# Two gated edge passes of a graph network: the edge MLP's inner layer in two halves on 128 partitions, weight products on alternating row halves, three and two groups ahead

## The chip, the cores and the metric

The kernel runs on one core of a Trainium2 chip. The metric is the device time of one execution in microseconds (us). Engines are named as in the profile: PE (TensorE), PEld (its weight loads), DVE (VectorE), ACT (ScalarE), POOL (GpSimd) and SP (SyncE, which here only issues DMAs).

## The reference, cut to what matters

Four graph layers run over 3,125 nodes and 103,125 edges in float32. Layers 0 and 2 have an MLP for each edge, whose outputs gate products of gathered node rows; these are then summed by target node. Layer 0:

```python
hid = jax.nn.silu(edge_scalars @ fc_w1 * _inv(R))        # R = 64, hidden 64
w = hid @ fc_w2 * _inv(FC_HID)                           # 224 numbers for each edge
es = h_s[edge_src]
ev = h_v[edge_src]
m_s1 = w1 * es * e0
...
agg_s = jax.ops.segment_sum(mid_s, edge_dst, num_segments=n) * inv_nn
agg_v = jax.ops.segment_sum(mid_v, edge_dst, num_segments=n) * inv_nn
```

Layer 2 is of the same form with 8 scalars for each edge (`edge_scalars @ fcW1`, 8 to 64) and 192 weights. Layer 1 has no MLP, layer 3 is an attention over edges; the change doesn't touch them.

## The kernel before

The edges, sorted by target node, are padded to 204 groups of 512, four tiles of 128 edges each. Function `edge_sums` is called twice, for layer 0 ("pass 0", names with e0) and layer 2 ("pass 2", e2). Layer 1's pass, `plain_sums`, stands between them ("the plain pass"); it gathers rows by the same four POOL instructions a group (line 753).

For one group k, `edge_sums` does this:

- SP loads the group's edge scalars, transposed, into one half of `attr` (line 531): 64 or 8 partitions by 512.
- PE multiplies them by the first MLP layer into a bank, the *hidden product* (line 587): 64 or 8 rows of the array, 512 columns. Output columns are padded from 64 to 96.
- ACT applies Silu and writes `hid` (line 566), 64 partitions by 512.
- PE multiplies, for each of the four tiles, 64 rows of `hid` by the second MLP layer, the *weight products* (line 594): 224 or 192 columns each, two tiles to a bank.
- ACT copies the group's source indices (line 560), and POOL issues four indirect DMAs that gather node rows (line 546).
- DVE compares target indices with a window (`eq`, line 641), spreads this to one-hots times the edge vector (`hot`, line 645), and multiplies the weights by the gathered rows (`ps`, `pv`, lines 652 and 656).
- PE sums the products into the window by matmuls with the one-hots, the *sums* (lines 607, 609, 612), all on 128 rows.
- DVE adds the window's sums to the accumulators (line 673).

The order of the work is written out by hand: each engine has a `step` that is called once for each group, and `at(d)` in it is the group d places ahead. The engines meet through counting semaphores. A wait on `k.done` is for group k itself, on `back2` for the group two before it (the buffers are double), on `back4` for the group four before it. PE's step before:

```python
if at(2):
    hidden(at(2))
if at(1):
    edge_weights(at(1))
if at(0):
    sums(at(0))
```

ACT's step before is `indices(at(2))`, then `hidden(at(0))`. DVE's step is the products of the next group, then the additions of the one before; it is not changed, nor is POOL's. The copy of the indices of group k waits for DVE's products of group k-4, the last readers of its row buffer. A loop turn holds four groups, since buffers are named by the group's number modulo 2 or 4.

Of the kernel before, what the change touches and what calls it, by code (L numbers as in the profile page):

```python
# [21 lines left out]
ACT = mybir.ActivationFunctionType  # L22
# [3 lines left out]
P = 128  # L26
# [4 lines left out]
GE = 512  # L31
TG = GE // P
# [21 lines left out]
class Core:  # L54
# [6 lines left out]
    def sb(self, name, shape, dt=F32, ctx=None):  # L61
        return (ctx or self.ctx).enter_context(self.nc.sbuf_tensor(name, shape, dt))
# [111 lines left out]
def weights_first(core, w, ins):  # L174


    put, loads, scales = weight_lists()
    w.post0 = core.sb("w_post0", [P, 9, 96])
    w.pre0 = core.sb("w_pre0", [P, 2, 192])
    w.fc0 = core.sb("w_fc0", [64, 1, 64 + 224])  # L180
    put_pre(put, w.pre0, ins["L0_gnn_lin1_ws"], ins["L0_gnn_sc_ws"], ins["L0_gnn_lin1_wv"], ins["L0_gnn_sc_wv"])
    put(w.fc0, 0, 0, 0, ins["L0_gnn_fc_w1"])
    put(w.fc0, 0, 0, 64, ins["L0_gnn_fc_w2"])

    ls, lv = ins["L0_gnn_lin2_ws"], ins["L0_gnn_lin2_wv"]
    cs, cv = 1 / 32 / math.sqrt(96), 1 / 32 / math.sqrt(128)
    put(w.post0, 0, 0, 0, ls[0:64, :], cs)
    for d in range(3):
        put(w.post0, 1, 32 * d, 0, ls[64:96, :], cs * INV3)
        put(w.post0, 2 + d, 64, 32 * d, lv[0:64, :], cv)  # L190
        put(w.post0, 5, 32 * d, 32 * d, lv[64:96, :], cv)
    for (d, j, k), sign in CROSS.items():
        put(w.post0, 6 + k, 32 * j, 32 * d, lv[96:128, :], cv * INV2 * sign)

    return [w.post0, w.pre0], loads, scales


def put_pre(put, pre, lin_s, sc_s, lin_v, sc_v):
# [8 lines left out]
def weights_later(core, w, ins):  # L207

    put, loads, scales = weight_lists()
    w.post1 = core.sb("w_post1", [P, 13, 96])  # L210
    w.post2 = core.sb("w_post2", [P, 6, 96])
    w.pre2 = core.sb("w_pre2", [P, 2, 192])
    w.fc2 = core.sb("w_fc2", [64, 1, 64 + 192])
    put_pre(put, w.pre2, ins["L2_gnn_W1_s"], ins["L2_gnn_W_sc_s"], ins["L2_gnn_W1_v"], ins["L2_gnn_W_sc_v"])
    put(w.fc2, 0, 0, 0, ins["L2_gnn_fcW1"])
    put(w.fc2, 0, 0, 64, ins["L2_gnn_fcW2"])


    c0, c1 = 1 / math.sqrt(96), math.sqrt(3 / 128)
    put(w.post1, 0, 0, 0, ins["L1_gnn_W1"], c0)  # L220
    for d in range(3):
        put(w.post1, 1 + d, 0, 32 * d, ins["L1_gnn_W3"], c1 * INV3)
        put(w.post1, 4, 32 * d, 32 * d, ins["L1_gnn_W4"], c1 * INV3)
        put(w.post1, 5 + d, 32 * d, 0, ins["L1_gnn_W2"], c0 * INV3)
        put(w.post1, 12, 32 * d, 32 * d, ins["L1_gnn_Wv"], 1 / math.sqrt(32))
    for (d, j, k), sign in CROSS.items():
        put(w.post1, 8 + k, 32 * j, 32 * d, ins["L1_gnn_W5"], c1 * INV6 * sign)
    put(w.post1, 11, 0, 0, ins["L1_gnn_Ws"], 1 / 8)


    ls, lv, la = ins["L2_gnn_W2_s"], ins["L2_gnn_W2_v"], ins["L2_gnn_W3"]
    cs = 1 / 8 / math.sqrt(10) / math.sqrt(96)
    put(w.post2, 0, 0, 0, ls[0:64, :], cs)
    put(w.post2, 0, 0, 64, la[0:64, :], cs * 0.1)
    for d in range(3):
        put(w.post2, 1, 32 * d, 0, ls[64:96, :], cs * INV3)
        put(w.post2, 1, 32 * d, 64, la[64:96, :], cs * INV3 * 0.1)
        put(w.post2, 2 + d, 64, 32 * d, lv[0:64, :], cs)
        put(w.post2, 5, 32 * d, 32 * d, lv[64:96, :], cs)
    return [w.post1, w.post2, w.pre2], loads, scales  # L240


def prepare(core, t, ins):
# [243 lines left out]
def edge_sums(core, t, name, acc, mlp):  # L487
# [8 lines left out]
    nc = core.nc  # L496
    names = ["attr_used", "indices_ready", "turns", "hidden_ready", "weights_ready", "sums_ready", "eq_ready", "products_ready", "added"]
    S = {n: core.sem(f"{name}_{n}") for n in names}
    attr_in = [core.sem(f"{name}_attr_loaded{h}") for h in range(2)]
    rows_in = [core.gpsimd_dma_sem(f"{name}_rows_gathered{h}") for h in range(4)]  # L500
    s_zero, s_win = core.sem(f"{name}_zeroed"), core.sem(f"{name}_windows")
    kinds = mlp.kinds
    with ExitStack() as ctx:
        sb = lambda n, s, d=F32: core.sb(f"{name}_{n}", s, d, ctx)
# [3 lines left out]
        hot = sb("hot", [P, 2, TG, 4, WIN])  # L508
        iota = sb("iota", [P, WIN])
        win = sb("win", [1, NG], I32)  # L510
        attr = sb("attr", [mlp.rin, 2, GE])
        hid = sb("hid", [64, 2, GE])
        ps = sb("prod_s", [P, 2, TG, 128])
        pv = sb("prod_v", [P, 2, TG, kinds, 96])
        block = ctx.enter_context(nc.Block())
# [4 lines left out]
        def passes(eng, step, ahead=0, behind=0):  # L520
            count = eng.value_load(t.passes[0:1, 0:1], min_val=1, max_val=NBIN)
            with eng.Fori(0, count) as p:
                run(eng, step, ahead, behind, base=eng.snap(p * IT))

        @block.sync
        def _(sp):
            def step(at):
                k = at(0)

                sp.wait_ge(S["attr_used"], k.back2)  # L530
                sp.dma_start(attr[:, k.h2, :], mlp.attrT[:, k.span(GE)]).then_inc(attr_in[k.h2], 16)

            passes(sp, step)

        @block.gpsimd
# [16 lines left out]
        @block.scalar  # L552
        def _(act):
            act.sem_inc(S["indices_ready"], CREDIT)
            act.sem_inc(S["hidden_ready"], CREDIT)

            def indices(k):

                act.wait_ge(S["products_ready"], k.back4)
                nc.scalar.copy(idx[:, k.h4, :], t.srcI[:, k.span(TG)]).then_inc(S["indices_ready"], 1)  # L560

            def hidden(k):
                act.wait_ge(S["attr_used"], k.done)

                act.wait_ge(S["weights_ready"], k.back2)
                nc.scalar.activation(hid[:, k.h2, :], hid_ps[k.h2][0:64, :], ACT.Silu,  # L566
                                     scale=mlp.scale).then_inc(S["hidden_ready"], 1)

            def step(at):
                if at(2):  # L570
                    indices(at(2))
                if at(0):
                    hidden(at(0))

            passes(act, step, ahead=2)

        @block.tensor
        def _(pe):
            pe.sem_inc(S["sums_ready"], CREDIT)
            pe.sem_inc(S["attr_used"], CREDIT)  # L580
            pe.sem_inc(S["weights_ready"], CREDIT)

            def hidden(k):
                pe.wait_ge(attr_in[k.h2], k.landed2(1))
                pe.wait_ge(S["hidden_ready"], k.back2)

                nc.tensor.matmul(hid_ps[k.h2][0:96, :], mlp.w[0:mlp.rin, 0, 0:96], attr[:, k.h2, :], start=True,  # L587
                                 stop=True).then_inc(S["attr_used"], 1)

            def edge_weights(k):  # L590
                pe.wait_ge(S["hidden_ready"], k.done)
                pe.wait_ge(S["products_ready"], k.back2)
                for j in range(TG):
                    last = nc.tensor.matmul(  # L594
                        w_ps[k.h2][j // 2][:, mlp.width * (j % 2):mlp.width * (j % 2 + 1)],
                        hid[:, k.h2, j * P:(j + 1) * P], mlp.w[:, 0, 64:64 + mlp.width], start=True, stop=True)
                last.then_inc(S["weights_ready"], 1)

            def sums(k):
                o = sum_ps[k.h2]  # L600
                pe.wait_ge(S["products_ready"], k.done)

                pe.wait_ge(S["added"], k.back2)
                for j in range(TG):
                    first, end = j == 0, j == TG - 1
                    hots = hot[:, k.h2, j, :, :].rearrange("p k w -> p (k w)")
                    nc.tensor.matmul(o[:, 0:4 * WIN], ps[:, k.h2, j, :], hots, start=first, stop=end,  # L607
                                     skip_group_check=True)
                    nc.tensor.matmul(o[0:96, 4 * WIN:5 * WIN], pv[:, k.h2, j, 0, :], hots[:, 0:WIN],  # L609
                                     start=False, stop=end, skip_group_check=True)  # L610
                    for q in range(1, kinds):
                        last = nc.tensor.matmul(o[0:96, (2 + 3 * q) * WIN:(5 + 3 * q) * WIN],  # L612
                                                pv[:, k.h2, j, q, :], hots[:, WIN:4 * WIN], start=False,
                                                stop=end, skip_group_check=True)
                last.then_inc(S["sums_ready"], 1)

            def step(at):
                if at(2):
                    hidden(at(2))
                if at(1):  # L620
                    edge_weights(at(1))
                if at(0):
                    sums(at(0))

            passes(pe, step, ahead=2)

        @block.vector
        def _(dve):
            for a in acc.halves[0]:
                nc.vector.memset(a, 0.0).then_inc(s_zero, 1)  # L630
            nc.vector.tensor_copy(iota[:], t.iotaW[:]).then_inc(s_win, 1)
# [1827 lines left out]
```

## Time and profile before

| | us |
|---|---|
| median of 3 runs | 7737.99 |
| lowest, highest | 7734.60, 7782.77 |
| the profiled execution | 7774.22 |
| its span, first to last instruction | 7772.5 |
| first and last gather of pass 0, starts | 159.9, 1315.7 |
| first and last gather of the plain pass, starts | 1579.5, 2650.8 |
| first and last gather of pass 2, starts | 2918.6, 4481.6 |

The profile is of one execution on the chip. Times in its rows are us from the start of the span. A float32 matmul of the program stands there as two instructions, each with its own weight load. Matmuls are pipelined and their ends are modelled, so that a start is surer than an end: a piece of PE's work is measured here from its first start to the start of the next piece. "PEclk" is the granted clock of TensorE: 1.00 is 2.4 GHz, 0.50 is 1.2 GHz, and a number between them is a mean over a stretch that has both.

### The profile page before, as it was taken

What the parts mean: (1) busy time and instruction counts of PE and PEld (TensorE: products, weight loads), DVE (VectorE), ACT (ScalarE), POOL (GpSimd) and SP (SyncE); (2) the same over time, 40 slices, a digit from 0 to 9 for tenths busy, and PEclk for the clock granted to TensorE, in tenths of its full rate; (3) what the DMA queues carried; (4) which work ended last, traced back from release to release, by engine and by line L of the source; (5) the groups of instructions that cost most, each with busy time, mean ns of one, the idle gap of its engine ahead of it and who ended that gap; (6) DMA issues with size and microseconds to landing.
All of it is one profiled execution on the core that took longest, in us unless ns stands there. A gap on an engine that the chain in (4) does not pass through costs nothing. (4 is left out here: it accounts for less than half of the span.)

```text
span 7772.5 us, 147724 instructions
## 1 busy us (share of the span) xinstructions
PE 6464.7 (83%) x38765; PEld 4809.2 (62%) x38765; DVE 5193.4 (67%) x18794; ACT 2522.2 (32%) x5779; POOL 4040.0 (52%) x4115
## 2 busy tenths in 40 slices
PE   4999999645555569999999965959999999999764
PEld 3888888244444437877878742427666666666553
DVE  4777777665555434454545457958888888888676
ACT  1222222100000001111111114737777777777300
POOL 2766665077777405444544400017777777777400
PEclk8999999666666656666666675559999999999898
DMA  1333332022222201111111110024444444444353
GB/s 55 83 80 80 80 80 63 11 56 62 62 62 63 41 11 48 44 45 44 45 43 45 44 30 25 1 45 132 130 130 130 129 130 130 130 130 130 107 144 99
DMA packets 335374, 582.43 MB, mean 75 GB/s; under 512 B 95419, under 2 KB 162616, under 8 KB 335202
## 3 DMA queue, kind: packets, MB, share of 16 engines
q0 software_dynamic: 183040, 362.91, 17.3%
q1 hardware_dynamic: 152290, 219.04, 10.1%
q8 instruction: 15, 0.25, 0.0%
q14 instruction: 29, 0.24, 0.0%
HBM read 510.05 MB, written 71.52 MB: 75 GB/s over the span
## 5 line engine op out<-in xcount | busy, mean ns | idle before, releaser
L546 POOL DMA_INDIRECT e_rows<-table_dram,e_idx x1632 | 1586.4, 972 | 1141.7 <-ACT e_idx L560 676.5
L1952 PE MATMUL bank<-x_w,x_hid 128*128 128x128 f32 x6528 | 949.7, 289 | 5.8 <-ACT x_hid L2001 5.8
L753 POOL DMA_INDIRECT e_rows<-table_dram,e_idx x816 | 824.0, 1010 | 248.4 <-issue 246.3
L1901 POOL DMA_INDIRECT message_rows_dram<-x_row,x_pidx x816 | 802.8, 984 | 264.5 <-issue 245.9
L1893 POOL DMA_INDIRECT x_y<-flow_table_dram,x_idx x816 | 785.2, 962 | 268.7 <-issue 205.7
L612 PE MATMUL bank<-e_hot,e_prod_v 128*96 128x96 f32 x4896 | 924.6, 304 | 0.0
L652 DVE TENSOR_TENSOR e_prod_s<-bank,e_rows 128x128 f32<-128x128 f32 x1632 | 462.0, 283 | 686.9 <-PE bank L594 672.1
L607 PE MATMUL bank<-e_hot,e_prod_s 128*128 128x128 f32 x3264 | 892.1, 364 | 0.6 <-DVE l_acc_x L673 0.6
L594 PEld LDWEIGHTS bank<-w_fc,e_hid 64*128 64x128 f32 x3264 | 669.6, 218 | 354.2 <-issue 330.5
L796 PE MATMUL bank<-e_rows,e_hot 128*128 128x160 f32 x1632 | 438.9, 439 | 516.3 <-DMA e_rows<-table_dram,e_idx 251.5
L1952 PEld LDWEIGHTS bank<-x_w,x_hid 128*128 128x128 f32 x6528 | 793.8, 192 | 104.2 <-ACT x_hid L2001 6.2
L594 PE MATMUL bank<-w_fc,e_hid 64*128 64x224 f32 (+1 forms) x3264 | 786.3, 389 | 17.1 <-ACT e_hid L566 17.1
L607 PEld LDWEIGHTS bank<-e_hot,e_prod_s 128*128 128x128 f32 x3264 | 650.6, 247 | 122.0 <-issue 122.0
L796 PEld LDWEIGHTS bank<-e_rows,e_hot 128*128 128x128 f32 x1632 | 369.0, 288 | 554.3 <-issue 280.6
L612 PEld LDWEIGHTS bank<-e_hot,e_prod_v 128*96 128x96 f32 x4896 | 675.8, 197 | 0.0
L656 DVE TENSOR_TENSOR e_prod_v<-bank,e_rows 128x288 f32<-128x288 f32 (+1 forms) x1632 | 647.9, 397 | 0.0
L1940 PE MATMUL bank<-x_w1b,x_scaled 128*128 128x256 f32 x1632 | 568.0, 430 | 87.7 <-DMA x_mask<-mask_rows_dram 57.3
L609 PEld LDWEIGHTS bank<-e_hot,e_prod_v 128*96 128x96 f32 x3264 | 595.6, 213 | 0.0
L2001 ACT ACTIVATE x_hid<-bank,x_gb 128x512 f32<-128x512 f32 x816 | 568.3, 776 | 46.7 <-PE bank L1929 46.7
L587 PE MATMUL bank<-e_attr,w_fc 64*96 64x512 f32 (+1 forms) x816 | 531.8, 737 | 22.9 <-DMA e_attr<-in_attr64T 12.2
L609 PE MATMUL bank<-e_hot,e_prod_v 128*96 128x32 f32 x3264 | 549.7, 256 | 0.0
L566 ACT ACTIVATE e_hid<-bank 64x512 f32<-64x512 f32 x408 | 241.1, 591 | 801.8 <-PE bank L587 801.2
(364 smaller groups left out, 10539.5 us busy)
## 6 DMA issues: line engine op xcount, KB each, us to landing
a_row<-message_rows_dram SPq DMA_DIRECT2D x204, 264.0 KB, 2.7
x_ea<-in_attr64T SPq DMA_DIRECT2D x408, 128.0 KB
x_scaled<-attn_rows_dram SPq DMA_DIRECT2D x408, 128.0 KB
e_rows<-table_dram,e_idx POOLq DMA_INDIRECT x2448, 2.6
e_attr<-in_attr64T SPq DMA_DIRECT2D x204, 128.0 KB
x_y<-flow_table_dram,x_idx POOLq DMA_INDIRECT x816
message_rows_dram<-x_row,x_pidx POOLq DMA_INDIRECT x816
g_row<-low_rows_dram SPq DMA_DIRECT2D x408, 1.0 KB
```

Source lines behind the costliest of these rows:

```text
L546: nc.gpsimd.indirect_dma_start(rows[:, k.h4, j, :], None, t.table, bass.IndirectOffsetOnAxis(ap=idx[:, k.h4, j:j + 1], axis=0)).then_inc(r ...
L594: last = nc.tensor.matmul(w_ps[k.h2][j // 2][:, mlp.width * (j % 2):mlp.width * (j % 2 + 1)], hid[:, k.h2, j * P:(j + 1) * P], mlp.w[:, 0, ...
L607: nc.tensor.matmul(o[:, 0:4 * WIN], ps[:, k.h2, j, :], hots, start=first, stop=end, skip_group_check=True)
L609: nc.tensor.matmul(o[0:96, 4 * WIN:5 * WIN], pv[:, k.h2, j, 0, :], hots[:, 0:WIN], start=False, stop=end, skip_group_check=True)
L612: last = nc.tensor.matmul(o[0:96, (2 + 3 * q) * WIN:(5 + 3 * q) * WIN], pv[:, k.h2, j, q, :], hots[:, WIN:4 * WIN], start=False, stop=end, ...
L656: last = nc.vector.tensor_tensor(pv[:, k.h2, j, :, :].rearrange("p q (i c) -> p q i c", i=3), w[:, 128:128 + 32 * kinds].rearrange("p (q c ...
L753: nc.gpsimd.indirect_dma_start(rows[:, k.h4, j, :], None, t.table, bass.IndirectOffsetOnAxis(ap=idx[:, k.h4, j:j + 1], axis=0)).then_inc(r ...
L796: last = nc.tensor.matmul(sum_ps[k.h2][:, 0:D], hot[:, k.h4, j, :, :].rearrange("p k w -> p (k w)"), rows[:, k.h4, j, :], start=j == 0, st ...
L1893: nc.gpsimd.indirect_dma_start(y[:, k.h4, j, :], None, a.table, bass.IndirectOffsetOnAxis(ap=idx[:, k.h4, j:j + 1], axis=0)).then_inc(rows ...
L1901: nc.gpsimd.indirect_dma_start(a.rows, bass.IndirectOffsetOnAxis(ap=pidx[:, k.h2, j:j + 1], axis=0), row[:, k.h2, j, :], None).then_inc(se ...
L1952: nc.tensor.matmul(o[:, s * O:(s + 1) * O], hid[:, s, c, e], w2[:, s, c, :], start=(j % 2 == 0 and s == 0 and c == 0), stop=False, skip_gr ...
L2001: last = nc.scalar.activation(hid[:, s, c, :], t_ps[c][:, :], ACT.Relu, scale=gb[:, s, c, 0:1], bias=gb[:, s, c, 1:2])
```

## The change

The weights of the MLP's first layer now stand twice on the diagonal of a 128 x 128 block, and those of its second layer twice, on partitions 0 to 63 and 64 to 127. A group's 512 columns of scalars come in two halves of 256, one on partitions 0 onward, the other on 64 onward, by two DMAs. The hidden product has 128 rows and 256 columns, also in pass 2, where 112 of its 128 rows are zeros. The Silu has 128 partitions by 256. The weight products take tiles in the order 0, 2, 1, 3, which stand on the lower, the upper, the lower and the upper 64 rows, and the two row halves write to different banks. PE runs the hidden product three groups ahead of the sums and the weight products two. ACT computes the Silu of the next group, then copies the indices of this one; a Silu of a spare column stands before the loop.

```diff
-    w.fc0 = core.sb("w_fc0", [64, 1, 64 + 224])
+    w.fc0 = core.sb("w_fc0", [P, 1, P + 224])
...
-    put(w.fc0, 0, 0, 0, ins["L0_gnn_fc_w1"])
-    put(w.fc0, 0, 0, 64, ins["L0_gnn_fc_w2"])
+    put_both_halves(put, w.fc0, ins["L0_gnn_fc_w1"], ins["L0_gnn_fc_w2"])
...
+def put_both_halves(put, fc, w1, w2):
+
+    for h in range(2):
+        put(fc, 0, 64 * h, 64 * h, w1)
+        put(fc, 0, 64 * h, P, w2)
...
-        attr = sb("attr", [mlp.rin, 2, GE])
-        hid = sb("hid", [64, 2, GE])
+        attr = sb("attr", [P, 2, GE // 2])
+        hid = sb("hid", [P, 2, GE // 2])
+        spare = sb("spare", [P, 2])
...
-                sp.dma_start(attr[:, k.h2, :], mlp.attrT[:, k.span(GE)]).then_inc(attr_in[k.h2], 16)
-
+                for h in range(2):
+                    sp.dma_start(attr[64 * h:64 * h + mlp.rin, k.h2, :],
+                                 mlp.attrT[:, k.span(GE, h * GE // 2, GE // 2)]).then_inc(attr_in[k.h2], 16)
+
+            sp.wait_ge(s_attr, 1)
             passes(sp, step)
...
-                nc.scalar.activation(hid[:, k.h2, :], hid_ps[k.h2][0:64, :], ACT.Silu,
+                nc.scalar.activation(hid[:, k.h2, :], hid_ps[k.h2][:, 0:GE // 2], ACT.Silu,
                                      scale=mlp.scale).then_inc(S["hidden_ready"], 1)
 
             def step(at):
-                if at(2):
-                    indices(at(2))
+                if at(1):
+                    hidden(at(1))
                 if at(0):
-                    hidden(at(0))
-
-            passes(act, step, ahead=2)
+                    indices(at(0))
+
+            act.wait_ge(s_spare, 1)
+            nc.scalar.activation(spare[:, 1:2], spare[:, 0:1], ACT.Silu)
+            passes(act, step, ahead=1)
...
-                nc.tensor.matmul(hid_ps[k.h2][0:96, :], mlp.w[0:mlp.rin, 0, 0:96], attr[:, k.h2, :], start=True,
+                nc.tensor.matmul(hid_ps[k.h2][:, 0:GE // 2], mlp.w[:, 0, 0:P], attr[:, k.h2, :], start=True,
                                  stop=True).then_inc(S["attr_used"], 1)
...
-                for j in range(TG):
-                    last = nc.tensor.matmul(
-                        w_ps[k.h2][j // 2][:, mlp.width * (j % 2):mlp.width * (j % 2 + 1)],
-                        hid[:, k.h2, j * P:(j + 1) * P], mlp.w[:, 0, 64:64 + mlp.width], start=True, stop=True)
+                for j in range(2):
+                    for h in range(2):
+                        half = slice(64 * h, 64 * h + 64)
+                        last = nc.tensor.matmul(
+                            w_ps[k.h2][h][:, mlp.width * j:mlp.width * (j + 1)],
+                            hid[half, k.h2, j * P:(j + 1) * P], mlp.w[half, 0, P:P + mlp.width], start=True, stop=True)
...
             def step(at):
+                if at(3):
+                    hidden(at(3))
                 if at(2):
-                    hidden(at(2))
-                if at(1):
-                    edge_weights(at(1))
+                    edge_weights(at(2))
                 if at(0):
                     sums(at(0))
 
-            passes(pe, step, ahead=2)
+            passes(pe, step, ahead=3)
...
         def _(dve):
+            nc.vector.memset(attr[:], 0.0).then_inc(s_attr, 1)
+            nc.vector.memset(spare[:], 0.0).then_inc(s_spare, 1)
```

On PE, at the start of pass 0, ahead of its loop and in the loop's first group, before the change (L587 is the hidden product, L594 the weight products, L607 the first of the sums; bank0 and bank1 are for hidden products, bank2 to bank5 for weights, bank6 and bank7 for sums):

```order
L587 MATMUL bank0<-e0_attr,w_fc0 96x512
L585 REGISTER_ALU
L587 MATMUL bank1<-e0_attr,w_fc0 96x512
L591 REGISTER_ALU
L594 MATMUL bank2<-w_fc0,e0_hid 128x224 x2
L594 MATMUL bank3<-w_fc0,e0_hid 128x224 x2
L153 UNCONDITIONAL_BRANCH
L153 ISA
L585 ISA
L587 MATMUL bank0<-e0_attr,w_fc0 96x512
```

The same place after the change (L599 is the hidden product, L608 the weight products):

```order
L599 MATMUL bank1<-e0_attr,w_fc0 128x256
L603 REGISTER_ALU
L608 MATMUL bank2<-w_fc0,e0_hid 128x224
L608 MATMUL bank3<-w_fc0,e0_hid 128x224
L608 MATMUL bank2<-w_fc0,e0_hid 128x224
L608 MATMUL bank3<-w_fc0,e0_hid 128x224
L596 ISA
L599 MATMUL bank0<-e0_attr,w_fc0 128x256
L603 REGISTER_ALU
L608 MATMUL bank4<-w_fc0,e0_hid 128x224
L608 MATMUL bank5<-w_fc0,e0_hid 128x224
```

Ahead of the loop there were two hidden products and one group of weights; now a third hidden product and a second group of weights stand there, so that in the loop each comes one group earlier against the sums. Within a group the weights go bank2, bank3, bank2, bank3 instead of twice the one and twice the other.

On ACT, pass 0, the first two groups of a loop turn before the change (L560 copies indices, L566 is the Silu):

```order
L560 ISA [waits e0_products_ready]
L560 ACT_TABLE_LOAD
L560 COPY e0_idx<-src_idx 128x4
L563 REGISTER_ALU
L566 ACT_TABLE_LOAD [waits e0_weights_ready]
L566 ACTIVATE e0_hid<-bank0 64x512 [waits e0_attr_used]
L559 REGISTER_ALU
L560 ISA [waits e0_products_ready]
L560 COPY e0_idx<-src_idx 128x4
L563 REGISTER_ALU
L566 ACTIVATE e0_hid<-bank1 64x512 [waits e0_weights_ready,e0_attr_used]
```

The same place after it (L576 is the Silu, L570 copies indices):

```order
L575 REGISTER_ALU [waits e0_attr_used]
L576 ACTIVATE e0_hid<-bank1 128x256 [waits e0_weights_ready]
L569 REGISTER_ALU
L570 ISA [waits e0_products_ready]
L570 COPY e0_idx<-src_idx 128x4
L573 REGISTER_ALU
L575 REGISTER_ALU [waits e0_attr_used]
L576 ACTIVATE e0_hid<-bank0 128x256 [waits e0_weights_ready]
```

The Silu, which waits for PE's hidden product, now stands ahead of the copy of the indices, and the turn holds no table load any more.

## Rows read from the trace of the kernel before

**Rows 1.** Busy time by stretch, pass 0, then pass 2; columns named in the first line.

```profile
core 0: us, PE busy (x) PEld busy (x) DVE busy (x) ACT busy (x) POOL busy (x), PEclk, DMA share, GB/s
200.00:1300.00 1100.00, 1100.00 (x8060) 928.45 (x8059) 856.73 (x3260) 273.52 (x480) 758.42 (x773) 1.00 0.31 81
3000.00:4450.00 1450.00, 1450.00 (x6317) 1160.06 (x6315) 727.03 (x2974) 265.90 (x465) 715.52 (x744) 0.62 0.18 44
```

**Rows 2.** POOL's gathers of passes 0, 2, plain; ns min/median/max, first and last start us.

```profile
L546 POOL DMA_INDIRECT e_rows<-table_dram,e_idx x816: 940/946/1367, 159.9 to 1315.7; - x164
...
L546 POOL DMA_INDIRECT e_rows<-table_dram,e_idx x816: 940/946/1248, 2918.6 to 4481.6; - x164
...
DMA to landing us min/median/max: 2.5/2.6/5.2
...
L753 POOL DMA_INDIRECT e_rows<-table_dram,e_idx x816: 942/946/1470, 1579.5 to 2650.8; - x164
```

**Rows 3.** Who waited for whom, 3000 to 4450: us in total, times, longest.

```profile
POOL e_rows L546 <- ACT e_idx L560: 535.6, 155, 5.9
...
DVE e_prod_s L652 <- PE bank L594: 426.5, 186, 3.7
```

**Rows 4.** Timeline of PE, pass 0: start us, us, line, operation, shape, count.

```profile
1010.11 0.49 PE L607 MATMUL bank<-e_hot,e_prod_s 128*128 128x128 f32 x2
...
1013.30 1.09 PE L587 MATMUL bank<-e_attr,w_fc 64*96 64x512 f32 x2
1014.24 1.67 PE L594 MATMUL bank<-w_fc,e_hid 64*128 64x224 f32 x8
1015.84 0.49 PE L607 MATMUL bank<-e_hot,e_prod_s 128*128 128x128 f32 x2
```

**Rows 5.** Timeline of PE, pass 2, at full and at half clock.

```profile
3605.11 1.09 PE L587 MATMUL bank<-e_attr,w_fc 8*96 8x512 f32 x2
3606.13 1.56 PE L594 MATMUL bank<-w_fc,e_hid 64*128 64x192 f32 x8
...
3616.48 0.79 PE L607 MATMUL bank<-e_hot,e_prod_s 128*128 128x128 f32 x2
...
3621.20 2.02 PE L587 MATMUL bank<-e_attr,w_fc 8*96 8x512 f32 x2
3623.15 2.93 PE L594 MATMUL bank<-w_fc,e_hid 64*128 64x192 f32 x8
3626.00 0.79 PE L607 MATMUL bank<-e_hot,e_prod_s 128*128 128x128 f32 x2
...
3638.59 0.61 PE L612 MATMUL bank<-e_hot,e_prod_v 128*96 128x96 f32 x2
```

**Rows 6.** Busy time by stretch, pass 2, around changes of the clock; columns as in Rows 1.

```profile
3605.10:3608.40 3.30, 3.30 (x18) 2.29 (x18) 1.55 (x5) 0.59 (x1) 2.39 (x3) 1.00 0.21 55
3608.50:3639.00 30.50, 30.50 (x115) 24.00 (x114) 14.01 (x60) 5.11 (x9) 12.50 (x14) 0.50 0.16 38
3639.10:3642.50 3.40, 3.40 (x19) 2.30 (x19) 1.02 (x3) 0.59 (x1) 2.49 (x4) 1.00 0.19 53
```

**Rows 7.** Timeline of DVE, pass 0, one group; brackets: idle before, and releaser.

```profile
1004.58 0.29 DVE L652 TENSOR_TENSOR e_prod_s<-bank,e_rows 128x128 f32<-128x128 f32 x1 [1.14 <-PE bank L594]
...
1006.84 0.43 DVE L673 TENSOR_TENSOR l_acc_a<-l_acc_a,bank 64x32 f32 x2
...
1008.67 0.69 DVE L645 TENSOR_TENSOR e_hot<-e_eq,edge_vec 128x512 f32<-128x512 f32 x1 [0.26 <-DVE e_eq L641]
```

**Rows 8.** Timeline of ACT, pass 2, at the start of a loop turn.

```profile
3628.29 1.28 ACT L560 ACT_TABLE_LOAD   x1 [4.45 <-DVE e_prod_v L656]
3629.59 0.19 ACT L560 COPY e_idx<-src_idx 128x4 int32 x1
...
3632.78 0.59 ACT L566 ACTIVATE e_hid<-bank 64x512 f32<-64x512 f32 x1 [1.70 <-PE bank L587]
```

**Rows 9.** Timeline of POOL at the same place.

```profile
3630.59 0.94 POOL L546 DMA_INDIRECT e_rows<-table_dram,e_idx  x1 [5.94 <-ACT e_idx L560]
3631.83 1.06 POOL L546 DMA_INDIRECT e_rows<-table_dram,e_idx  x1 [0.30 <-issue]
```

More of the change, by code:

```diff
@@ L193, in weights_first @@
         put(w.post0, 6 + k, 32 * j, 32 * d, lv[96:128, :], cv * INV2 * sign)
-    return [w.post0, w.pre0], loads, scales
+    return [w.post0, w.pre0, w.fc0], loads, scales
+def put_both_halves(put, fc, w1, w2):
+    for h in range(2):
+        put(fc, 0, 64 * h, 64 * h, w1)
+        put(fc, 0, 64 * h, P, w2)
 def put_pre(put, pre, lin_s, sc_s, lin_v, sc_v):
@@ L212, in weights_later @@
     w.pre2 = core.sb("w_pre2", [P, 2, 192])
-    w.fc2 = core.sb("w_fc2", [64, 1, 64 + 192])
+    w.fc2 = core.sb("w_fc2", [P, 1, P + 192])
     put_pre(put, w.pre2, ins["L2_gnn_W1_s"], ins["L2_gnn_W_sc_s"], ins["L2_gnn_W1_v"], ins["L2_gnn_W_sc_v"])
-    put(w.fc2, 0, 0, 0, ins["L2_gnn_fcW1"])
-    put(w.fc2, 0, 0, 64, ins["L2_gnn_fcW2"])
+    put_both_halves(put, w.fc2, ins["L2_gnn_fcW1"], ins["L2_gnn_fcW2"])
     c0, c1 = 1 / math.sqrt(96), math.sqrt(3 / 128)
@@ L239, in weights_later @@
         put(w.post2, 5, 32 * d, 32 * d, lv[64:96, :], cs)
-    return [w.post1, w.post2, w.pre2], loads, scales
+    return [w.post1, w.post2, w.pre2, w.fc2], loads, scales
 def prepare(core, t, ins):
@@ L501, in edge_sums @@
     s_zero, s_win = core.sem(f"{name}_zeroed"), core.sem(f"{name}_windows")
+    s_attr, s_spare = core.sem(f"{name}_attr_zeroed"), core.sem(f"{name}_spare_zeroed")
     kinds = mlp.kinds
@@ L583, in hidden @@
             def hidden(k):
-                pe.wait_ge(attr_in[k.h2], k.landed2(1))
+                pe.wait_ge(attr_in[k.h2], k.landed2(2))
                 pe.wait_ge(S["hidden_ready"], k.back2)
-                nc.tensor.matmul(hid_ps[k.h2][0:96, :], mlp.w[0:mlp.rin, 0, 0:96], attr[:, k.h2, :], start=True,
+                nc.tensor.matmul(hid_ps[k.h2][:, 0:GE // 2], mlp.w[:, 0, 0:P], attr[:, k.h2, :], start=True,
                                  stop=True).then_inc(S["attr_used"], 1)
```

## The prediction

> **What bounds the kernel now.** I read the page's clock line first, then the busy time of each engine in the two gated passes, the starts of POOL's gathers, the waits, and a piece of PE's timeline from each pass. Pass 0 is the first gated edge pass, pass 2 the second; between them lies the plain pass, which the change doesn't touch. A group is 512 edges, 204 groups a pass.
>
> In both passes PE is busy for the whole stretch, but pass 0 has a granted clock of 1.00 (2.4 GHz) and pass 2 one of 0.62, a mixture of 1.2 and 2.4 GHz [rows 1]. That PE sets the pace follows from the starts of the gathers, four to a group [rows 2]: 815 steps take 1155.8 us in pass 0 (5.67 us a group) and 1563.0 us in pass 2 (7.67), while the same POOL instruction in the plain pass takes 1071.3 us (5.26), where POOL hardly waits for anybody. So POOL could give 5.26 in both gated passes. DVE and POOL wait meanwhile [rows 3]: in pass 2 POOL waits 535.6 us of 1450 for ACT's copies of the indices, which wait for products, which wait for PE's weight products.
>
> PE's group in pass 0 [rows 4]: sums 1010.11 to 1013.30, 3.19 us; hidden product 0.94; weight products 1.60; together 5.73, with nothing between. In pass 2 at half clock [rows 5]: sums 4.72, hidden 1.95, weights 2.85, together 9.52, again without a hole.
>
> Pass 2 does less work than pass 0 and is slower, so its clock is the larger prize. What PE did around the changes [rows 6]: from 3605.1 to 3608.4 the clock was 1.00; PE ran the hidden product on 8 rows [rows 5], then the weight products on 64, and the clock was 0.50 for the next 30 us. The short full stretches begin behind a run of sums on 128 rows, as at 3639 [rows 5], and end behind the 8-row product and the weights. In pass 0, where the hidden product has 64 rows, the clock never fell between 200 and 1300 [rows 1].
>
> **The change, part by part.**
>
> *Hidden product.* 128 rows by 256 columns instead of 64 (or 8) by 512. Half the columns, so at best 0.47 of 0.94 us; no gain at all is the other end. I take 0.55: half, and some for weights of 128 columns instead of 96. Saves 0.4 us a group at full clock, 0.9 at half.
>
> *Weight products.* As many products of the same size, but neighbours use different row halves of the array and different banks. No row here has two neighbours on different rows. The bounds are half the time, 0.80, and all of it, 1.60; I take 1.2, as near to one end as to the other. "TensorE: Matmul & The Clock Gate" (Trainium skill, Part 3, row tiling) says that products in different row groups run side by side and that weights load under a running product only where the row group differs. No run yet shows it; by the rule 0.80 holds and pass 0 is POOL's at 5.26, by the row of 1.60 PE sets 5.34, 16 us more over the pass.
>
> *PE in sum, pass 0:* 3.19 + 0.55 + 1.2 = 4.94 us, with ends 4.46 and 5.73. That is under POOL's 5.26: PE stops being the bound.
>
> *What is late next.* DVE's group without waits [rows 7]: products 1004.58 to 1006.84, 2.26; additions, comparison and one-hots to 1009.36, 2.52; in sum 4.78, under 5.26 too. POOL is next, at 5.26 from the plain pass. If its gathers ran at their median, 0.946 + 0.30 between two [rows 2, 9], it would be 4.98; that is the low end.
>
> *Order and depth.* Hidden runs 3 groups ahead of the sums and weights 2. Since DVE's products of a group now find weights one step older, the 426.5 us of 1450 that DVE waits for weights in pass 2 [rows 3] should vanish, and the like in pass 0; this is no gain by itself where PE had no hole. But ACT now has the Silu of group s+1 ahead of the indices of group s. That Silu waits for a hidden product which stands behind the sums of s-3 on PE. Behind the waiting Silu queue the index copies, and POOL waits for them. The ring is: products of s-3 done, weights 0.80 to 1.60, sums 3.19, hidden 0.47 to 0.94, Silu at most 0.59 (the 512-column one [rows 8]), copy 0.19, three gather steps of 1.31 and a landing of 2.6 [rows 2], products 2.26: 14.0 to 15.3, with some 0.5 for handing over 14.5 to 15.8, for three groups: 4.8 to 5.3 a group. It stands beside POOL's 5.26 and doesn't pass it by more than 0.04, but it is the tightest cover here.
>
> *ACT tables.* Before, each loop turn of four groups loads two tables of 1.28 us [rows 8], once holding POOL for 5.94 us [rows 9]. With Silu loaded ahead and first in the turn they are gone. Their cover in pass 0 was PE; in pass 2 they delay gathers that are early again two groups later. I give them no gain of their own.
>
> *DMA and setup.* Two half loads of attributes instead of one on SP's queue, which issues nothing else in the pass; zeroing of attributes, one Silu and four small weight loads, once. Charged 2 us a pass, against 0 to 5.
>
> *Pass 2.* At full clock PE needs less than in pass 0 (one product per tile fewer), and POOL's 5.26 holds. At half clock: sums 4.72, hidden 0.98 to 1.95, weights 1.43 to 2.85: 7.13 to 9.52; I take 8.1. Which clock? The 8-row product, the one thing that pass 2 had before each fall and pass 0 had not, is gone: the new one uses all 128 rows (padded with zeros), for half the time. Against it stands that PE will wait some 1.4 us a group. I take 5% of the groups at half clock: 0.95 x 5.26 + 0.05 x 8.1 = 5.40.
>
> **The sum.** 815 steps are 203.75 groups. Pass 0: 1155.8 - 1071.3 = 84.5 saved. Pass 2: 1563.0 - 203.75 x 5.40 = 1563 - 1100 = 463 saved. Setup -4. Together 543.5. The profiled execution took 7774.2, so 7230.7; the median of the runs, 7738.0, is 36.2 under it, so 7194.5, say 7195 us.
>
> Low end: both passes at 4.98 a group (1015), 140 + 548 - 4 = 684 saved: 7055. High end: nothing in pass 0, 30% of pass 2 at half clock (6.11, 1245): 318 saved: 7420.
>
> **Rivals.**
>
> *The clock of pass 2 still alternates.* For it: PE now waits in every group, and the falls of before came with weights and waits too [rows 6]. Against: the 8-row product is gone. At half and half 6.68 us a group, 1361; saved 84.5 + 202 - 4 = 282: 7455.
>
> *The new order on ACT binds.* A gather landing is mostly 2.6 us but was as long as 5.2 [rows 2]. If that were usual, the ring is 18.4 for three groups, 6.1 each: pass 0 1250, 94 lost, pass 2 1250, 313 won: about 7525.
>
> *The halves don't run side by side.* Pass 0 at 5.34, 1088, and half clock at 8.65 in 5% of pass 2: 68 + 457 - 4 = 521 saved: 7217. It lies in the range and changes little; I count it with the forecast.
>
> *The clock falls in both passes: slower.* PE is never without work in pass 0 now, and afterwards it waits in every group. Half clock stretches PE's pieces by 1.91 (hidden 1.02 to 1.95 [rows 5]): 4.94 becomes 9.45, 1925 us for pass 0, 770 lost; pass 2 at 8.1, 1650, loses 87. All at half clock that is 857 + 4 lost; all at full clock 572 gained; so from four tenths of the groups at half clock the change loses. At six tenths: about 290 lost, 8030. Against it: the clock of pass 0 is 1.00 with 64-row products for 2.54 of 5.73 us, and after the change fewer rows lie idle. "TensorE: Matmul & The Clock Gate" (Trainium skill, Part 1) ties the clock to how busy the engine has lately been, which would count the new waits against the change. The trace agrees only in part: in pass 2 PE was busy 1450.00 of 1450.00 us at a clock of 0.62.
>
> *No change,* because some wait that I don't see takes PE's place at the old pace: 7738.
>
> **How the numbers follow.** Forecast, with or without the halves side by side, 0.76; alternating clock 0.13; order on ACT 0.04; no change 0.03; clock falls in both 0.04. The time is the forecast's, 7195; from 7055 to 7420 it leaves out under 2 in 10. A measurement of this kernel tells about 1% from no change. Faster 0.93, same 0.03, slower 0.04.
>
> **What would show it right or wrong.** Right: gather starts of 5.2 to 5.4 us a group in both passes; POOL's waits mostly "issue"; PE with holes ahead of the weight products; clock 1.00 in pass 0 and over 0.9 in pass 2; two table loads for the gated passes' Silu instead of one or more a turn; hidden near 0.55; weights near 0.80 or 1.60, which settles the overlap. Wrong: a clock under 0.8 in either pass; POOL waiting for ACT in every group while ACT waits for the hidden product; PE busy throughout; DVE waiting for rows while POOL waits too.

## The result, and the profile after

The changed kernel takes 7183.52 us, the median of 4 runs (7176.8 to 7189.7). The kernel before took 7754.09, the median of the 4 runs that were compared with it. The ratio is 0.9261 [0.9225, 0.9297]: 7.4% faster. The profiled execution took 7184.55 against 7774.22, so 589.7 us are to be found.

They lie in the two gated passes. The changed kernel's gathers, in pass 0, in pass 2, and in the plain pass (count, ns min/median/max, first and last start in us):

```profile
L556 POOL DMA_INDIRECT e_rows<-table_dram,e_idx x816: 940/946/1461, 160.5 to 1231.8; - x164
...
L556 POOL DMA_INDIRECT e_rows<-table_dram,e_idx x816: 940/946/1430, 2833.5 to 3892.7; - x164
...
L769 POOL DMA_INDIRECT e_rows<-table_dram,e_idx x816: 942/946/1471, 1492.9 to 2565.8; - x164
```

| | before [rows 2] | after | saved | predicted |
|---|---|---|---|---|
| pass 0, 815 steps | 1155.8 | 1071.3, 5.26 a group | 84.5 | 84.5 |
| pass 2, 815 steps | 1563.0 | 1059.2, 5.20 a group | 503.8 | 463 |
| all the rest | | | 1.4 | -4 |
| sum | | | 589.7 | 543.5 |

Busy time by stretch, pass 0, then pass 2 (columns as in [rows 1]):

```profile
200.00:1200.00 1000.00, 905.95 (x7982) 772.76 (x7981) 849.70 (x3232) 88.42 (x380) 735.92 (x760) 0.99 0.31 87
...
2800.00:3900.00 1100.00, 832.04 (x6932) 692.56 (x6931) 810.30 (x3289) 96.54 (x410) 812.67 (x818) 0.97 0.25 65
```

PE no longer fills either stretch (906 of 1000, 832 of 1100), and the clock of pass 2 is 0.97 instead of 0.62. PE's timeline, three places of pass 0, then one of pass 2, where [rows 4, 5] showed no hole:

```profile
598.61 0.62 PE L599 MATMUL bank<-e_attr,w_fc 128*128 128x256 f32 x2
599.16 1.03 PE L608 MATMUL bank<-w_fc,e_hid 64*128 64x224 f32 x8
600.12 0.49 PE L621 MATMUL bank<-e_hot,e_prod_s 128*128 128x128 f32 x2
...
603.22 0.62 PE L599 MATMUL bank<-e_attr,w_fc 128*128 128x256 f32 x2
605.20 1.03 PE L608 MATMUL bank<-w_fc,e_hid 64*128 64x224 f32 x8 [1.35 <-DVE e_prod_v L672]
606.49 0.46 PE L621 MATMUL bank<-e_hot,e_prod_s 128*128 128x128 f32 x2 [0.27 <-issue]
...
609.57 0.62 PE L599 MATMUL bank<-e_attr,w_fc 128*128 128x256 f32 x2
610.12 1.03 PE L608 MATMUL bank<-w_fc,e_hid 64*128 64x224 f32 x8
611.29 0.49 PE L621 MATMUL bank<-e_hot,e_prod_s 128*128 128x128 f32 x2
...
3306.41 0.92 PE L608 MATMUL bank<-w_fc,e_hid 64*128 64x192 f32 x8 [1.51 <-DVE e_prod_v L672]
3307.36 0.49 PE L621 MATMUL bank<-e_hot,e_prod_s 128*128 128x128 f32 x2
```

Where no hole lies between, as from 598.61 on, the hidden product takes 0.55 us (0.94 before) and the weight products 0.96 to the next start (1.60 before). From 610.12 it is 1.17 to the next start, but 0.14 of that is a small hole: the sums wait for DVE's additions, which come right behind its products. The large hole stands ahead of the weight products: they wait for DVE to free the banks.

The waits between 200 and 1200 in pass 0 (us in total, times, longest):

```profile
ACT e_hid L576 <- PE bank L599: 872.0, 182, 9.8
POOL e_rows L556 <- issue: 246.3, 734, 2.1
DVE e_prod_s L668 <- DMA e_rows<-table_dram,e_idx: 107.7, 183, 2.8
...
PE bank L621 <- DVE l_acc_x L689: 39.7, 165, 0.3
PE bank L608 <- DVE e_prod_v L672: 37.3, 81, 2.2
...
POOL e_rows L556 <- ACT e_idx L570: 17.8, 26, 3.5
```

And between 2850 and 3850 in pass 2:

```profile
POOL e_rows L556 <- issue: 233.6, 755, 2.1
PE bank L608 <- DVE e_prod_v L672: 211.9, 184, 2.8
DVE e_prod_s L668 <- DMA e_rows<-table_dram,e_idx: 206.8, 192, 2.6
...
POOL e_rows L556 <- ACT e_idx L570: 5.3, 14, 1.4
```

Against [rows 3] the direction has turned round. DVE waits for rows that POOL's gathers bring and no longer for weights, PE waits for DVE, and POOL's wait for ACT in pass 2 fell from 535.6 us of 1450 to 5.3 of 1000. ACT's groups by line in the same stretch of pass 2 hold no table load any more (busy, mean ns, then idle before them and releaser):

```profile
L576 ACT ACTIVATE e_hid<-bank 128x256 f32<-128x256 f32 x193 | 74.0, 383 | 912.3 <-PE bank L599 909.0 <-issue 3.4
L570 ACT COPY e_idx<-src_idx 128x4 int32 x193 | 35.8, 185 | 0.0
```

### The profile page after: what moved, and what is told of

It is laid out like the page before. It is cut to its first block and busy times, and to the rows that moved or that the text cites. A ratio compares the mean times of both kernels' runs of the same rounds, so it can differ in the third digit from the quotient of the medians.

```text
span 7182.8 us, 148964 instructions
## 1 busy us (share of the span) xinstructions
PE 5538.1 (77%) x38765; PEld 4104.9 (57%) x38765; DVE 5196.6 (72%) x18800; ACT 2135.5 (30%) x5581; POOL 4051.1 (56%) x4115
## 3 DMA queue, kind: packets, MB, share of 16 engines
q0 software_dynamic: 183040, 362.91, 17.8%
## 5 line engine op out<-in xcount | busy, mean ns | idle before, releaser
L626 PE MATMUL bank<-e_hot,e_prod_v 128*96 128x96 f32 x4896 | 783.9, 270 | 0.0
L621 PE MATMUL bank<-e_hot,e_prod_s 128*128 128x128 f32 x3264 | 712.7, 301 | 73.6 <-DVE l_acc_x L689 46.9
L576 ACT ACTIVATE e_hid<-bank 128x256 f32<-128x256 f32 x408 | 156.4, 383 | 1934.0 <-PE bank L599 1890.9
L608 PE MATMUL bank<-w_fc,e_hid 64*128 64x224 f32 (+1 forms) x3264 | 402.6, 363 | 296.2 <-DVE e_prod_v L672 272.3
L621 PEld LDWEIGHTS bank<-e_hot,e_prod_s 128*128 128x128 f32 x3264 | 504.0, 195 | 197.8 <-issue 111.7
L626 PEld LDWEIGHTS bank<-e_hot,e_prod_v 128*96 128x96 f32 x4896 | 558.4, 168 | 0.0
L608 PEld LDWEIGHTS bank<-w_fc,e_hid 64*128 64x128 f32 x3264 | 277.9, 188 | 450.0 <-ACT e_hid L576 212.1
L1153 DVE TENSOR_TENSOR order_hot<-order_iota,order_bins 128x392 bf16<-128x392 bf16 x408 | 213.2, 569 | 404.0 <-PE bank L1245 400.8
L2080 DVE SCALAR_TENSOR_TENSOR x_z<-x_y,a_attn,bank 128x256 f32<-128x256 f32 x816 | 337.6, 476 | 230.6 <-issue 116.1
L623 PE MATMUL bank<-e_hot,e_prod_v 128*96 128x32 f32 x3264 | 459.9, 223 | 0.0
```

The lines of the kernel that those rows point to most:

```text
L608: last = nc.tensor.matmul(w_ps[k.h2][h][:, mlp.width * j:mlp.width * (j + 1)], hid[half, k.h2, j * P:(j + 1) * P], mlp.w[half, 0, P:P + ml ...
```

## The experiments

Pitches are worked out as above: from the first to the last start of the gathers, over their steps, four steps to a group unless it is said otherwise.

### Was it the 8-row product that took the clock down?

The kernel before, with one edit: pass 2's hidden product reads 64 rows, of which 56 hold zeros (the weights of those rows are zeros too).

```diff
...
-        attr = sb("attr", [mlp.rin, 2, GE])
+        attr = sb("attr", [64, 2, GE])
...
-                nc.tensor.matmul(hid_ps[k.h2][0:96, :], mlp.w[0:mlp.rin, 0, 0:96], attr[:, k.h2, :], start=True,
+                nc.tensor.matmul(hid_ps[k.h2][0:96, :], mlp.w[0:64, 0, 0:96], attr[:, k.h2, :], start=True,
...
+            nc.vector.memset(attr[:], 0.0).then_inc(s_attr, 1)
...
```

> The kernel before, with one thing changed: in pass 2 the hidden product runs on 64 rows of the array, 56 of them zeros, instead of 8. The same columns, the same order, the same depth, pass 0 untouched. Theory (the 8-row product is what takes pass 2's clock down): the clock of pass 2 goes from 0.62 to over 0.9 and its gathers from 7.67 to 5.2 to 5.5 us a group, as POOL then sets the pace; pass 0 stays at 5.67; time 7754 - 204 x 2.3 = about 7280, from 7250 to 7350. Rival (the clock comes with less PE work, not with the rows): PE has as much to do as before, so the clock stays at 0.6 to 0.7 and the time within 1% of 7754.

7278.61 us, ratio 0.9374 [0.9334, 0.9414]. A stretch of pass 2, and its gathers:

```profile
2950.00:3830.00 880.00, 831.26 (x5759) 684.49 (x5758) 662.37 (x2709) 234.98 (x422) 673.87 (x677) 0.99 0.27 66
```
```profile
L548 POOL DMA_INDIRECT e_rows<-table_dram,e_idx x816: 942/946/1467, 2922.1 to 3981.6; - x164
```

The clock is 0.99, and pass 2 takes 1059.5 us, as in the changed kernel (1059.2), with the same product of 512 columns, the same weight products and the same order as before. Zeros in 56 rows alone give 503.5 us of pass 2. So the 8-row product was the cause, and the halves are not needed for that part of the gain; pass 0 stays at 1155.8.

### Order and depth alone

The kernel before with the new order: PE three and two groups ahead, ACT's Silu ahead of the copy, Silu's table loaded before the loop.

```diff
-                if at(2):
-                    indices(at(2))
+                if at(1):
+                    hidden(at(1))
                 if at(0):
-                    hidden(at(0))
+                    indices(at(0))
...
+                if at(3):
+                    hidden(at(3))
                 if at(2):
-                    hidden(at(2))
-                if at(1):
-                    edge_weights(at(1))
+                    edge_weights(at(2))
...
```

> The kernel before with only the order of the change: hidden product 3 groups ahead, weight products 2, ACT's Silu ahead of the indices and its table loaded before the loop. Shapes as before. Theory: PE's work is unchanged, 5.73 us a group in pass 0, and the 8-row product is still there, so pass 0 stays near 5.7 us a group, pass 2's clock near 0.62 and its pace at 7.4 to 7.8; time 7700 to 7780. Rival (depth is what gains, since DVE and POOL no longer wait for the weights): pass 2 under 7.0 us a group, time under 7600.

7814.34 us, ratio 1.0072 [1.0047, 1.0096]: a little slower, above what was expected. Its gathers in pass 0:

```profile
L548 POOL DMA_INDIRECT e_rows<-table_dram,e_idx x816: 940/946/1450, 159.3 to 1338.6; - x164
```

That is 5.79 us a group against 5.67, but both figures take in the ends of the pass, where the gathers run ahead of PE or behind it. Between 200 and 1300 the loss is smaller:

```profile
200.00:1300.00 1100.00, 1094.76 (x7999) 921.40 (x7998) 853.25 (x3243) 128.81 (x382) 721.97 (x763) 1.00 0.31 79
```

PE is still busy nearly throughout, and it runs 7,999 matmul instructions where it ran 8,060 before [rows 1], 0.8% fewer. Pass 2 is 1547.8 us at a clock of 0.64, against 0.62 before: the order does next to nothing for the clock. What it moves is DVE's wait. In the same stretch of pass 0, in the kernel before:

```profile
DVE e_prod_s L652 <- PE bank L594: 198.2, 192, 1.2
```

And with the new order:

```profile
DVE e_prod_s L657 <- DMA e_rows<-table_dram,e_idx: 206.8, 188, 3.0
```

DVE no longer waits for weights, but it waits as long for rows.

### The halves alone

The changed kernel with the order of before on PE and ACT (the last diff, backwards; the spare Silu ahead of the loop goes too).

> The kernel after with the order of before on PE and ACT: hidden product 2 ahead, weights 1, indices ahead of the Silu with two table loads a loop turn. The halves and the alternation stay. Theory (shapes and clock make the gain, the order none): both passes stay at POOL's 5.2 to 5.35 us a group, time within 1% of 7184, 7170 to 7250. Rival (the depth is needed once PE is faster, because DVE waits for weights and a table load holds the indices): 5.6 us a group or more in either pass, time over 7270.

7156.01 us, ratio 0.9214 [0.9174, 0.9253], faster than the 7170 to 7250 that were expected. Pass 0:

```profile
L556 POOL DMA_INDIRECT e_rows<-table_dram,e_idx x816: 942/946/1372, 160.7 to 1193.2; - x164
```

1032.5 us, 5.07 a group, against 5.26 with the new order; pass 2 is the same (1060.0). The halves bring all of the gain, and the new order gives 39 us of it back in pass 0. (The medians differ by 27.5 us; outside pass 0 the profiled execution of the changed kernel was some 10 us the shorter.) Whether pass 0 needs both shorter products was not tested. By an estimate from PE's 5.73 us, the shorter hidden product alone would leave 5.34 and the shorter weight products alone 5.09; only both together come under POOL's 5.07. Where the 39 us go is seen in the gathers' line over pass 0 (busy us, mean ns, then idle before them and its releasers). First the changed kernel:

```profile
L556 POOL DMA_INDIRECT e_rows<-table_dram,e_idx x816 | 789.4, 967 | 284.3 <-issue 262.1 <-ACT e_idx L570 22.3
```

And the halves alone:

```profile
L556 POOL DMA_INDIRECT e_rows<-table_dram,e_idx x816 | 785.2, 962 | 249.7 <-issue 247.0 <-ACT e_idx L570 2.7
```

The busy time differs by 4.2 us, the idle time by 34.6, of which 19.6 is named as a wait for ACT's copies. The rest stands under "issue", whose longest gap was 2.1 us in the changed kernel and 0.3 here: it is waiting too, of which the profile doesn't name the end. DVE waits in the halves alone only for rows, as in the changed kernel, and no longer for weights.

### Which part of the order costs

The changed kernel with ACT's order of before only (PE stays at 3 and 2; the spare Silu ahead of the loop goes, so that a turn loads two tables again), and the changed kernel with PE's depth of before only (ACT keeps the Silu first, which closes the ring over two groups instead of three).

```diff
-                if at(1):
-                    hidden(at(1))
+                if at(2):
+                    indices(at(2))
                 if at(0):
-                    indices(at(0))
+                    hidden(at(0))
...
```

> The kernel after with ACT's order of before (indices two groups ahead of the Silu, two table loads a loop turn); PE keeps 3 and 2 ahead. Theory (in pass 0 the ring through ACT's new order holds the gathers at 5.26 us a group, where POOL alone would give 5.07): pass 0 falls to 5.05 to 5.15, pass 2 stays at 5.15 to 5.25, time 7140 to 7170. Rival (it is PE's depth that costs the 0.19 us in pass 0): pass 0 stays at 5.2 to 5.3, time 7175 to 7200.

```diff
-                if at(3):
-                    hidden(at(3))
                 if at(2):
-                    edge_weights(at(2))
+                    hidden(at(2))
+                if at(1):
+                    edge_weights(at(1))
```

> The kernel after with PE's depth of before (2 and 1) and ACT's order of after (Silu, then indices). The same ring, but closed over two groups instead of three: products 2.26, sums 3.1, hidden product 0.56, Silu 0.38, copy 0.19, three gather steps 3.75, landing 2.5, handing over 0.5, in sum 13.2 for two groups. Theory: pass 0 at 6.4 to 6.8 us a group, pass 2 (sums 2.4, products 1.9) at 5.7 to 6.2, more if its clock falls; time about 7590, from 7450 to 7750. Rival (ACT's order is not what holds the gathers): both passes at 5.0 to 5.3, time 7140 to 7200.

With ACT's old order: 7163.54 us, ratio 0.9227 [0.9189, 0.9265], pass 0 at 5.11 a group. The gathers' line over that pass:

```profile
L556 POOL DMA_INDIRECT e_rows<-table_dram,e_idx x816 | 793.5, 972 | 249.7 <-issue 233.0 <-ACT e_idx L570 16.7
```

The idle time is back at the 249.7 us of the halves alone. So all of the waiting, 0.17 of the 0.19 us a group, comes from the Silu that stands ahead of the copy of the indices; what is left against 5.07 is longer gathers (972 ns against 962). In pass 2 this kernel shows something of use:

```profile
2830.00:3830.00 1000.00, 846.07 (x6498) 721.36 (x6497) 745.65 (x3049) 224.23 (x476) 767.64 (x763) 0.87 0.27 66
```

The clock is 0.87, and still pass 2 runs at 5.24 a group: PE's slack hides the falls. POOL's longest wait there is 0.3 us, as in the halves alone, and its gathers are a little longer (1006 ns in the mean against 996), which is the whole difference. Why the clock is lower here than in either neighbour was not settled.

With the ring over two groups: 8524.68 us, ratio 1.098 [1.0935, 1.1024]; 8.88 us a group in pass 0 and 8.15 in pass 2. The direction was expected, the size not. The stretch and the waits in pass 0:

```profile
200.00:1100.00 900.00, 574.46 (x4208) 508.57 (x4207) 455.47 (x1719) 46.61 (x200) 382.51 (x405) 0.79 0.21 52
```
```profile
ACT e_hid L576 <- PE bank L599: 845.7, 100, 14.5
POOL e_rows L556 <- ACT e_idx L570: 402.3, 50, 9.2
DVE e_prod_s L668 <- DMA e_rows<-table_dram,e_idx: 380.6, 54, 8.7
PE bank L621 <- DVE l_acc_x L689: 325.5, 51, 7.7
```

POOL now waits for ACT, ACT for PE, DVE for POOL's rows, and PE's sums for DVE's additions: each holds the next. The expectation had left out those additions (1.3 us) and some 0.8 us from the copy's end to the first gather, and the clock fell to 0.79 and stretched PE's part of the ring. PE's timeline, two groups in a row:

```profile
599.07 0.80 PE L621 MATMUL bank<-e_hot,e_prod_s 128*128 128x128 f32 x2 [6.31 <-DVE l_acc_x L689]
...
604.52 0.62 PE L599 MATMUL bank<-e_attr,w_fc 128*128 128x256 f32 x2
...
606.03 0.49 PE L621 MATMUL bank<-e_hot,e_prod_s 128*128 128x128 f32 x2
...
609.13 0.62 PE L599 MATMUL bank<-e_attr,w_fc 128*128 128x256 f32 x2
```

The sums behind the wait take 5.45 us, the next ones 3.10. The three terms (1.3, 0.8 and 2.35) come to 4.45 us of the 4.6 by which two groups (17.8) exceed the expected 13.2. "TensorE: Matmul & The Clock Gate" (Trainium skill, Part 1) sets the clock by how busy the engine has been; this run agrees in that a PE that waits more has a lower clock (0.79). The kernel before doesn't follow it: its PE never waited at 0.62 [rows 1], and with 56 rows of zeros the clock was 0.99 with PE waiting a little. There the measurement decides.

### Must neighbours be on different row halves?

The changed kernel, with the two tiles of the lower half first, then the two of the upper.

```diff
-                for j in range(2):
-                    for h in range(2):
+                for h in range(2):
+                    for j in range(2):
```

> The kernel after with the weight products in the order lower, lower, upper, upper row half (tiles 0, 1, 2, 3). Theory: the overlap of neighbours on different halves goes for two of three neighbour pairs, so the products of a group take 1.3 to 1.5 us in pass 0 instead of 1.03; PE then needs 0.55 + 1.5 + 3.1 = 5.2 us at most, still about POOL's 5.26, so the time stays within 0.7% of 7184. Rival (the alternation carries part of the gain): pass 0 at 5.4 us a group or more, or the clock of pass 2 under 0.85; time over 7235.

7200.57 us, ratio 0.9272 [0.9232, 0.9312]; pass 0 1073.6 us. The theory that neighbours must alternate is refuted by PE's timeline, and by what was under way on this line 20 ns after its first start (count, ns min/median/max, first and last start):

```profile
600.41 1.03 PE L608 MATMUL bank<-w_fc,e_hid 64*128 64x224 f32 x8
```
```profile
L608 PE MATMUL bank<-w_fc,e_hid x2: 424/438/453, 600.4 to 600.4; 64*128 64x224 f32 x2
```

1.03 us as with alternation, and two matmuls start together although the program's first four instructions (two products of two each) are all of the lower half. In the kernel before, with one half only, the second starts 0.19 us behind the first. The reading that fits is that the upper half's product overtakes the lower half's second one; the rows don't name the half that a matmul stands on, so this is argued and not shown. "TensorE: Matmul & The Clock Gate" (Trainium skill, Part 3) says that matmuls start and end strictly in program order; read as above, these rows differ from it.

### Is POOL the bound, and what is next?

The changed kernel with three gathers a group instead of four, and with a fifth one into a buffer that nothing reads.

```diff
...
-                for j in range(TG):
+                for j in range(3):
...
```

> The kernel after without the fourth gather of each group in the two gated passes (that tile's rows are zeros, so a quarter of the edges is left out of the sums). All else as after. Theory (POOL's issue sets both passes): pass 0 falls to the next bound, DVE's 4.8 and PE's 0.56 + 1.15 + 3.1 = 4.8, so 4.8 to 5.0 us a group; pass 2 to PE's and DVE's 4.1 to 4.5; time 7184 - 70 - 190 = about 6920, from 6870 to 6990. Rival (PE, its clock or DVE sets the pace of pass 2): pass 2 stays at 5.0 us a group or more, time over 7100.

```diff
...
+                nc.gpsimd.indirect_dma_start(
+                    fifth[:, k.h4, :], None, t.table,
+                    bass.IndirectOffsetOnAxis(ap=idx[:, k.h4, 0:1], axis=0)).then_inc(rows_in[k.h4], 16)
...
```

> The kernel after with a fifth gather in each group of the two gated passes, into a buffer that nobody reads but whose landing DVE waits for. It computes all. One gather step is 1.25 to 1.31 us. Theory (POOL's issue sets the pace, and PE's longer waits lower the clock only in part, since the products stay on 64 and 128 rows): 6.3 to 6.6 us a group in both passes, clock of pass 2 between 0.75 and 0.97, time 7184 + 2 x 204 x 1.27 = about 7700, from 7640 to 7780. Rival (waiting alone takes the clock down, and PE then sets the pace): clock under 0.7 and over 7 us a group in either pass, time over 7850.

Three gathers: 6900.19 us, ratio 0.8885 [0.8849, 0.8922]; 4.81 us a group in pass 0 (160.9 to 1139.7) and 4.26 in pass 2 (2736.5 to 3603.2), over 611 steps of three. Stretches of the two passes:

```profile
200.00:1100.00 900.00, 873.36 (x7863) 751.23 (x7862) 827.85 (x3181) 87.00 (x374) 572.79 (x562) 1.00 0.31 78
2760.00:3580.00 820.00, 763.50 (x6563) 636.23 (x6564) 755.81 (x3089) 89.81 (x386) 551.19 (x579) 1.00 0.25 62
```

In pass 0 PE is busy for 873 of 900 us and so sets nearly all of the pace: its group without holes is 0.55 + 0.96 + 3.10 (sums, 600.12 to 603.22 in the changed kernel) = 4.61, and the other 0.2 us hold waits, mostly for DVE's products and additions. In pass 2 PE is busy for 763.5 / (820 / 4.26) = 3.97 us a group.

Five gathers: 7710.30 us, ratio 0.9929 [0.9901, 0.9957]. Gathers of the first four of each group, pass 0 and pass 2:

```profile
L557 POOL DMA_INDIRECT e_rows<-table_dram,e_idx x816: 942/946/1297, 160.2 to 1450.6; - x164
...
L557 POOL DMA_INDIRECT e_rows<-table_dram,e_idx x816: 942/946/1445, 3061.6 to 4413.4; - x164
```

Over 203.6 groups that is 6.34 and 6.64 us a group, 1.27 and 1.33 a gather. Stretches of the two passes:

```profile
200.00:1400.00 1200.00, 938.63 (x7967) 805.49 (x7968) 849.68 (x3224) 88.41 (x380) 911.15 (x948) 0.96 0.34 85
3100.00:4400.00 1300.00, 964.32 (x6656) 825.30 (x6657) 765.36 (x3131) 91.29 (x393) 1001.85 (x979) 0.83 0.27 64
```

POOL's issue sets the pace with five gathers as with four; with three it no longer does. PE waits longer here than in the changed kernel, and the clock is lower, 0.96 and 0.83 against 0.99 and 0.97, without PE coming to set the pace.

### The version with the old order and one table load

The changed kernel with the order of before on PE and ACT, as in the halves alone, but with the spare Silu ahead of the loop kept, so that the turns hold no table load.

> The kernel after with PE's and ACT's order of before, but the Silu of a spare column ahead of the loop kept, so that no table is loaded in a loop turn. It computes all. Theory (tables of 2.57 us a turn hold POOL for the 37 us that it waits for ACT in pass 2 of the halves alone, and for next to nothing in pass 0): pass 0 at 5.05 to 5.1 us a group, pass 2 at 5.0 to 5.2; time 7115 to 7160, at least as fast as the halves alone (7156). Rival (the tables cost nothing because the indices come two groups early): 7150 to 7160.

7151.43 us, the median of 6 runs (7145.82 to 7160.66), ratio 0.9212 [0.9183, 0.924]: the fastest seen of the kernels that compute all. Against the halves alone (7156.01) the tables give nothing that can be told. The interval overlaps that of the changed kernel, but pass 0 at 5.06 a group is 40.9 us shorter, and the span 7143.7 against 7182.8.

## Why the prediction was right, and where it was off

**PE gives way to POOL: right.** PE's group in pass 0 was forecast as 0.55 + 1.2 + 3.19 = 4.94; without holes it is 0.55 + 0.96 + 3.10 = 4.61. The run with three gathers, at 4.81, shows the next bound: PE with short waits for DVE. The runs with three and five gathers show that POOL bounds the passes.

**Weight products: nearer to the low end.** 0.96 us where 0.80 (halves side by side) and 1.60 (not) stood, and 1.2 was taken. The halves do run beside each other, and save 0.64 of the 0.80 us that could be saved. That settles the overlap. To the time the 0.24 us between 1.2 and 0.96 matter nothing, since POOL hides either.

**Pass 2's clock: the right cause.** The 8-row product was named, and padding it alone brought the clock back.

**Pass 2's size: the term that was mis-sized.** It was 0.95 x 5.26 + 0.05 x 8.1 = 5.40 a group; measured are 5.20, 40.8 us less over the pass. The clock was 0.97, so that about a twentieth of the time was at half clock, as taken. But a half-clock group doesn't cost 8.1: PE needs 3.97 of 5.20 us there at full clock and catches up behind a short fall, as the 0.87 of the run with ACT's old order shows at 5.24. That part is 29 us of the 40.8. The other 12 come from POOL's own pace, 5.20 here against 5.26 in the plain pass.

**Pass 0's 84.5 us: the right number for a reason half wrong.** The plain pass's 5.26 was taken for POOL's pace. POOL can do 5.06 to 5.07 there, as the two kernels with the old order show. The rest is the ring through ACT, forecast at 4.8 to 5.3 and priced at nothing beyond 0.04. It was called the tightest cover, and it did bind, by 0.15 to 0.19 us a group. One of the signs named for being wrong showed with it: DVE waits for rows (107.7 us of 1000) while POOL waits too. That both come to 5.26 is chance.

**Order and depth: no gain, as forecast, but a cost.** Alone they lose 0.7%; taken out of the changed kernel they give some 39 us back in pass 0. DVE's wait for weights is gone, as forecast. The order alone takes it away, and so do the halves alone; with the order alone a wait for rows stands in its place, so that nothing is won. The tables have no measurable worth, as forecast.

**The absolute number.** The forecast saving was 46.2 us too small (40.8 in pass 2, 5.4 in all the rest), and 36.2 were taken off for the profiled execution of before being above its median, which was not so after (7184.55 against 7183.52). The two nearly cancel, 7195 against 7183.5, so that the total is closer than its terms by luck.

**Rivals.** The alternating clock and the halves that don't run side by side are refuted by the rows. That the order on ACT binds is true in part, at a fifth of a microsecond instead of one. The slower case (waits take the clock down) didn't come, but a lower clock beside longer waits is seen with five gathers (0.83 in pass 2, hidden by POOL) and with the ring over two groups (0.79 in pass 0, at 8524.68 us). The chances had a slip: the four rivals priced outside the range hold 0.24 together, more than the 2 in 10 that it was said to leave out.

## What to carry to other kernels

A matmul on few rows can cost far more than its own time, by the clock of all that follows: pad its rows with zeros first, and look at the granted clock in that stage. When an engine stops being the bound, the next figure is that of the engine behind it without waits, and a half-clock stretch counts only as far as it exceeds the slack. A wait put ahead of an independent step on the same engine, as the Silu ahead of the copy on ACT, joins two rings; where it is not needed for the gain, leave the order as it was.

## What the runs showed that was not expected

- Two of the weight products start together even where the program has two of the same row half in a row, and the four products of a group take 1.03 us in either order.
- The gather instruction on POOL has one median, 946 ns, but means by stage: in the halves alone 962 ns in pass 0, 996 in pass 2 and 1015 in the plain pass, with 0.30 to 0.31 us between two. So POOL's own pace differs, 5.07, 5.20 and 5.28 a group, and one pass's pace is only near that of another.
- With a clock of 0.87 pass 2 took only 0.04 us a group more than with 0.97, and POOL didn't wait for it.
